# Gate product written to the transposed tile, and the gate job's loads earlier in SyncE's order

### What does this kernel compute?

```python
h = (x - mu) * rsqrt(var + 1e-5) * ln_g + ln_b
x_in, gate = split(h @ w_in + b_in, 2, axis=-1)          # 256 -> 2 * 256
gate = sigmoid(gate)
u = silu(depthwise_conv3x3(x_in, conv_w) + conv_b)
y_row = bid(u in row order)       # scan forward and backward, halved
y_col = bid(u in column order)    # the same with rows and columns exchanged
y = 0.5 * (y_row + y_col) * gate
out = x + y @ w_out + b_out
```

### What does the change do?

Four edits. VectorE writes the gate product to `xt_g` and no longer over `sg`; TensorE projects out from `xt_g`; ScalarE, which overwrites `xt_g` in the next job, waits for the projection out instead of the gate projection. SyncE's load of `sg` waits for the gate product instead of the projection out. SyncE's load of the next job's `xg` moves from late in the step to its head. The load of `sg` follows it, ahead of the convolution's loads, in every step but the first of a period, where it stays behind the store of the sums.

```diff
                 def step(s, e):
                     half = s // HALF
+                    def load_sums():
+
+                        g = g_job(n, s)
+                        if par == 0 and s in (0, 4, 8):
+                            wait_alone(sp, s_stored[s // 4], n * 16)
+                        wait_alone(sp, y_done, before(g))
+                        sp.dma_start(sg[:, :, :],
+                                     s_d[g_image(n, par)][:, :, bass.ds((s + par * PER_UNIT) * JOB, JOB)]
+                                     .rearrange("k p t -> p k t")).then_inc(sg_loaded, 16)
+
+                    if gate:
+                        g = g_job(n, s) + 1
+                        if not static or n > 2 or s > 1:
+                            wait_alone(sp, o_stored[(s + 1) % 3], ((n - 2) * (PER_UNIT // 3) + (s + 1) // 3) * 16)
+                        load_xg(g, (s + 1) % 3)
+                    if gate and s > 0:
+                        load_sums()
                     if conv and s < PER_UNIT - 1 or s == PER_UNIT - 1 and (not static or -2 <= n <= UNITS - 3):
                         load_conv_input(s, e)
...
                     if storing and s == 0:
                         store_sums(0)
-                    if gate:
-                        g = g_job(n, s)
-                        if par == 0 and s in (0, 4, 8):
-                            wait_alone(sp, s_stored[s // 4], n * 16)
-                        wait_alone(sp, o_proj, before(g))
-                        sp.dma_start(sg[:, :, :],
-                                     s_d[g_image(n, par)][:, :, bass.ds((s + par * PER_UNIT) * JOB, JOB)]
-                                     .rearrange("k p t -> p k t")).then_inc(sg_loaded, 16)
+                    if gate and s == 0:
+                        load_sums()
...
                     if scan:
                         load_tab(0)
-                    if gate:
-                        g = g_job(n, s) + 1
-                        if not static or n > 2 or s > 1:
-                            wait_alone(sp, o_stored[(s + 1) % 3], ((n - 2) * (PER_UNIT // 3) + (s + 1) // 3) * 16)
-                        load_xg(g, (s + 1) % 3)
...
                     if gate:
-                        project_out(gg, [sg[:, k, :] for k in range(KH)])
+                        project_out(gg, [xt_g[:, k, :] for k in range(KH)])
...
                         act.wait_ge(g_turned, finished(gg))
-                        act.wait_ge(g_proj, before(gg))
+                        act.wait_ge(o_proj, before(gg))
...
                     act.wait_ge(g_proj, finished(TAIL + t - 2))
+                    if t == 0:
+                        act.wait_ge(o_proj, before(TAIL))
...
-                    dve.scalar_tensor_tensor(out=sg[:, :, :], in0=ps_g[:, :, 0:JOB], scalar=1.0, in1=sg[:, :, :],
+                    dve.scalar_tensor_tensor(out=xt_g[:, :, :], in0=ps_g[:, :, 0:JOB], scalar=1.0, in1=sg[:, :, :],
                                              op0=ALU.add, op1=ALU.mult).then_inc(y_done, 1)
```

### What does the profiler show before the change?

One profiled execution on the slowest core, in us unless ns is written; L12 is line 12 of the kernel. 1 busy time (PEld: TensorE's weight loads), 2 busy tenths in 40 slices (PEclk: granted clock), 3 DMA queues, 4 the chain that ended last, 5 costly groups with the idle time before them and its releaser, 6 DMA issues.

```text
span 3136.2 us, 48541 instructions
## 1 busy us (share of the span) xinstructions
PE 2804.5 (89%) x17480; PEld 1641.1 (52%) x17480; DVE 2747.9 (88%) x3224; ACT 1894.6 (60%) x3282; POOL 1163.7 (37%) x1157
## 2 busy tenths in 40 slices
PE   4688676799999999999999999999999988876599
PEld 2343232455555555555555555555655544544377
DVE  4513999999999999999999999999999999999823
ACT  4667354667575766667575767667676745353254
POOL 3322555535363635455353435354443500000000
PEclk8899988899999999999999999999999999999899
DMA  7776787898989898999989898999989897964521
GB/s 246 265 195 177 197 229 208 238 285 257 299 241 299 245 298 253 278 275 270 283 244 302 246 306 249 294 260 280 271 254 295 232 285 202 281 190 157 189 113 66
DMA packets 420272, 764.73 MB, mean 244 GB/s; under 512 B 42049, under 2 KB 282177, under 8 KB 420033
## 3 DMA queue, kind: packets, MB, share of 16 engines
q1 hardware_dynamic: 395840, 695.55, 77.0%
q10 hardware_dynamic: 24192, 66.07, 5.3%
HBM read 521.62 MB, written 239.86 MB: 243 GB/s over the span
## 4 chain that ended last, share of the span: by engine, by line
issue 44%; POOL 32%; DVE 10%; PE 9%; DMA 2%; ACT 2%; SPq 1%; POOLq 0%; ACTq 0%; DVEq 0%
POOL ln_x L839 10%; POOL lt L834 6%; POOL ln_x L841 6%; POOL lt L835 5%; PE ps_o L574 3%; POOL ln_gt L849 3%; PE ps_x L541 2%; POOL ln_ring L844 2%; DVE hs L992 2%; DVE hs L1029 1%; DVE hs L1011 1%; PE ps_g L541 1%; PE ps_c L541 1%; DVE u_col L1024 1%; DMA xin_scratch<-xs 1%
## 5 line engine op out<-in xcount | busy, mean ns | idle before, releaser
L562 PE MATMUL ps_c<-cb,wc 128*32 128x380 f32 (+1 forms) x9216 | 842.1, 501 | 23.2 <-ACT slot L684 22.6
L834 POOL TENSOR_SCALAR lt<-mv 128x3 f32<-128x3 f32 x192 | 206.1, 1074 | 1270.9 <-DVE mv L974 1270.9
L541 PE MATMUL ps_x<-xt_x,w_in_sb 128*128 128x384 f32 x1536 | 565.9, 513 | 56.0 <-ACT xt_x L728 56.0
L574 PE MATMUL ps_o<-w_out_sb,sg 128*128 128x256 f32 x2016 | 551.1, 406 | 0.0
L541 PE MATMUL ps_g<-xt_g,w_in_sb 128*128 128x384 f32 x1440 | 511.4, 498 | 17.9 <-ACT xt_g L721 16.6
L562 PEld LDWEIGHTS ps_c<-cb,wc 128*32 128x32 f32 x9216 | 267.2, 112 | 478.1 <-issue 428.9
L574 PEld LDWEIGHTS ps_o<-w_out_sb,sg 128*128 128x128 f32 x2016 | 439.8, 258 | 70.8 <-issue 29.0
L541 PEld LDWEIGHTS ps_x<-xt_x,w_in_sb 128*128 128x128 f32 x1536 | 285.6, 195 | 324.6 <-issue 113.9
L743 ACT ACTIVATE ps_g<-ps_g,more 128x384 f32<-128x384 f32 x336 | 172.5, 552 | 382.1 <-PE ps_g L541 382.1
L721 ACT ACTIVATE xt_g<-ps_g,cols 128x384 f32<-128x384 f32 x336 | 206.8, 666 | 313.9 <-PE ps_g L535 313.7
L541 PEld LDWEIGHTS ps_g<-xt_g,w_in_sb 128*128 128x128 f32 x1440 | 259.6, 189 | 261.1 <-issue 94.0
(11 more groups left out here) (107 smaller groups left out, 3978.4 us busy)
## 6 DMA issues: line engine op xcount, KB each, us to landing
tab<-ratio_scratch SPq DMA_DIRECT2D x386, 384.0 KB, 5.1
cb<-xin_scratch SPq DMA_DIRECT2D x768, 192.0 KB, 5.4
xin_scratch<-xs SPq DMA_DIRECT2D x192, 384.0 KB, 5.8
xa<-in_x_dram SPq DMA_DIRECT2D x182, 384.0 KB, 5.0
xg<-in_x_dram SPq DMA_DIRECT2D x181, 384.0 KB, 6.1
scan_scratch<-slot SPq DMA_DIRECT2D x84, 768.0 KB, 7.9
sg<-scan_scratch SPq DMA_DIRECT2D x168, 384.0 KB, 4.3
out_dram<-xg ACTq DMA_DIRECT2D x168, 384.0 KB, 5.0
```

What stands on the lines that cost most here:

```text
L541: ins = pe.matmul(ps_t[:, j, 0:JOB], w_in_sb[:, k, first + j * P:first + (j + 1) * P], src[:, k, :], start=(k == 0), stop=(k == KH - 1))
L562: ins = pe.matmul(acc[b][WIDE * g:WIDE * (g + 1), :, lo:hi], wc[:, j, g, dw + 1, b, :], cb[e][:, g, :, lo + dw:hi + dw], start=(dw == 0), ...
L574: ins = pe.matmul(o, parts[k].rearrange("c (p i) -> c i p", i=TILES)[:, t, :], w_out_sb[:, k, :], start=False, stop=(k == KH - 1))
L834: pool.tensor_scalar(lt[:, 0, :], mv[:, :, 1], 1.0, LN_EPS, ALU.mult, ALU.add).then_inc(ln_step, 1)
```

### How fast was the old version?

| what | value |
|---|---|
| median of 3 runs | 3142.84 us (3136.8 to 3145.28) |
| profiled execution, its own time | 3138.01 us |
| its span | 3136.2 us |
| TensorE busy | 2804.5 us (89%) |
| VectorE busy | 2747.9 us (88%) |
| ScalarE busy | 1894.6 us (60%) |
| GpSimd busy | 1163.7 us (37%) |
| TensorE busy from 1000 to 1500 us | 489.90 us of 500 |
| VectorE busy from 1000 to 1500 us | 484.02 us of 500 |
| `xg` load, median from issue to landing | 6.1 us |
| `xa` (x job's tile) load | 5.0 us |
| `sg` load | 4.3 us |
| `out` store | 5.0 us |
| `scan_scratch` store | 7.9 us |

### What did the forecast say?

TensorE and VectorE were both taken as close to full (489.90 and 484.02 of 500 us busy). With 17 us taken off and 3 given back, 3142.84 - 14 = 3129 us, range 3116 to 3144.

### What happened to the run time?

Slower: a run takes 0.54% more time than it did.

The changed kernel takes 3157.82 us (median of 4 runs, 3155.52 to 3160.8) beside 3143.11 us for the kernel before (4 runs). The ratio is 1.0054, with a 95% interval of 1.0037 to 1.0072: slower by about 17 us by the ratio, well clear of the spread of the runs. The profiled execution spans 3159.0 us. Work did not grow: TensorE is busy 2798.7 us and VectorE 2744.9 us, within 0.3% of before. The granted clock of TensorE is 0.971, before 0.969. So all the loss is waiting.

What follows compares the result with a forecast made beforehand.

Steps and rivals of the forecast that it cites:

- The change shortens no operation, and the new tile and ScalarE's new wait are free: Gate steps: gate product costs the same into the other tile; ScalarE waits for TensorE's later transpose anyway; size 0.
- TensorE's 15.1 us of waits for the gate tile go: Period starts: with the xg load at the head of SyncE's step, 15.1 us go, about 17 us in all.
- VectorE can use it, as it waits 40.7 us for tanh: Gate periods: VectorE can use most of the about 17 us, as its 40.7 us tanh wait hangs on TensorE.
- The 46.2 us of waits for the gate product are not touched by any load: TensorE's 46.2 us of idle time come where VectorE is behind with scans and additions; no load changes them.
- The earlier sums matter little, since VectorE almost never waits for them: SyncE's earlier load of the sums: said to matter little, with no size given.
- 3 us given back for a VectorE nearly full and for transfers that crowd: Deduction of 3 us from the 17 us gain, for VectorE itself nearly full and for crowding transfers.
- the course that came true: SyncE's head wait makes the x tile's load slip: 0.15 us in each of 168 gate steps, 25 us; chance of slower 0.08.

### Why was the prediction wrong?

3129 us were forecast, 14 us less than before; 3157.82 us were measured.

**Main cause.** The change put SyncE's wait for the out store at the head of its step, in front of the convolution's four loads. Until then those loads (768 KB) had left in a stretch in which SyncE had nothing else to do; now SyncE stood idle there for about 3.2 us, and they left in one burst with the loads that VectorE needs soon. Moving only these loads back in front of the wait took the changed kernel from 1.0054 of the time before (3157.82 us) to 0.992 (3115.23 us). The wait alone, put into the kernel before with nothing else changed, cost 0.34% (3150.02 us); with the gate tile's load and its wait back at their old place the loss was gone (median 3140.61 us, 1.0012, though three of its ten runs took over 3150 us). How the rest of the loss divides over the single loads behind the wait was not separated.

**Behind the wait, the order decides which load is late, not whether one is.** In the changed kernel, with the x tile last in the burst, VectorE waited 34.4 us for the x tile and 21.8 us for the sums; with the x tile moved in front of the convolution's loads it waited 3.8 and 2.0 us for them and 42.1 us for the ratio tables, at 3162.15 us. The time follows the sum of VectorE's waits, not one of them. The two columns of differences below are over stretches of unequal length, about 2500 and 2000 us, and each row is one trace:

| kernel | end of the first scan period to end of the last, us | against before | VectorE's waits, 700 to 2700 us | against before |
|---|---|---|---|---|
| before | 2526.8 | | 48.2 | |
| changed | 2547.5 | +20.7 | 70.2 | +22.0 |
| before, with the wait alone | 2541.6 | +14.8 | 59.6 | +11.4 |
| changed, convolution's loads ahead of the wait | 2502.4 | -24.4 | 28.7 | -19.5 |
| changed, convolution's loads behind the x tile's | 2543.5 | +16.7 | 64.4 | +16.2 |

**Point by point.**

- *The change shortens no operation, and the new tile and ScalarE's new wait are free.* Right: with both loads back at their old places in SyncE's order, and only the tile and its waits changed, the kernel took 3137.11 us, ratio 0.9996.
- *TensorE's 15.1 us of waits for the gate tile go.* Right: in the changed kernel none of them is left between 700 and 2700 us.
- *VectorE can use it, as it waits 40.7 us for tanh.* Right as a mechanism, and too small: with the convolution's loads ahead of the wait, the wait for tanh fell to 20.1 us and the kernel gained 24 us, where 17 were forecast ahead of any deduction. In the changed kernel it fell to 13.0 us, and the waits for the x tile and the sums took more than that back.
- *The 46.2 us of waits for the gate product are not touched by any load.* Wrong. They grew to 79.8 us, since the product is made by VectorE, and a VectorE that waits for a tile in one step comes late to the next product.
- *The earlier sums matter little, since VectorE almost never waits for them.* Wrong in the changed kernel: those waits went from 4.0 to 21.8 us. At the start of a period the store of the sums left right behind the convolution's loads, and the load that waits for it followed after 5.9 us instead of 3.3.
- *3 us given back for a VectorE nearly full and for transfers that crowd.* This is the step that failed. The 3 us had no working behind them. What they stood for cost about 42 us: 3157.82 us with the new wait ahead of the convolution's loads, 3115.23 us with those loads ahead of it. The prediction did name the course that came true, the new wait, the convolution's loads and the x tile's slip behind it, with 3154 us, but gave it 8% of the chances.

What could have been read ahead of time? In the trace of the kernel before, the out store was issued at 1511.08 us. With its median landing time of 5.0 us the wait would end, by this estimate, at about 1516.1; gate tile and sums take 0.4 us each to issue and the four convolution loads 1.94 us, so SyncE would be free again at about 1518.8, ahead of 1520.3, when the x tile's load was due. With the 7.0 us that this very store took to land it would be free at 1520.8, 0.5 us late. VectorE began to read that tile at 1527.09, 6.8 us after its load was issued, of which 5.0 us are the median flight: some 1.8 us of slack. So the issue times alone showed that the margin was thin, on DMA engines that were 0.92 busy on the mean, and not that it would be used up. What used it up were longer flights and issues once the loads left together: in the step shown of the changed kernel the store took 7.9 us to land, the convolution's loads 2.60 us to issue, and the x tile's load left 2.7 us late; in the steady state that load then flew 6.8 us in the median.

The Trainium skill states, in DMA: Bandwidth & Descriptors, section Anatomy of one DMA — SWDGE (gpsimd) path, that the DMA engines never wait on semaphores: such a wait is done by the sequencer that issues the transfer, ahead of the dispatch, while the DMA engines work off their queues. For SyncE's loads the traces agree: in the steps shown nothing that stood behind the wait was issued before the out store had landed, and around the wait's end the DMA share fell to 0.86 in the changed kernel and to 0.57 with the wait alone.

### What carries over to other kernels?

A load moved to the front of an in-order queue takes its wait along, and the wait holds all that stands behind it: before moving it, lay the moment at which its wait ends, with long landing times and not only the median, beside the issue times and the slack of each transfer behind, and put what is already free to go, the largest package first, in front of it. When the DMA engines are nearly full, moving a late package can merely change who waits, as it did here; judge such a move by the whole idle time of the engine that binds, not by the wait that it was meant to remove.

### What was unexpected?

- A wait of SyncE of 3.3 us on the mean (403.0 us in 122 waits), in steps of about 14 us, was enough to let the DMA engines run short, although in the kernel before they are 0.92 busy on the mean. In the step shown of the kernel with the wait alone, SyncE issued nothing for 5.6 us, and the DMA engines were then 0.57 busy at 160 GB/s for 2.4 us, right after 395 GB/s.
- Issuing takes time of its own in that queue: the four convolution loads took 1.94 us to issue in the step shown of before and 2.60 us in that of the changed kernel, where gate tile and sums had been issued just ahead, and the x tile stood behind them.
- The same x tile load of 384 KB landed after a median of 5.0 us before, 6.8 us behind the burst and 5.7 us with the convolution's loads moved behind it.
